# First attention stage with the exponential taken before the transposes of the scores, and loops laid out on fetch blocks

### Which function is being tuned?

```python
h = einsum('bnf,ef->bne', patches, W) + b              # 768 -> 192
x = layernorm(h)
h1 = rmsnorm(x, norm1_w)
q, k, v = h1 @ wq, h1 @ wk, h1 @ wv                    # 8 heads, 64 / 64 / 24 wide
bias = (qr + uk + vr) * scale                          # qr, vr: relative positions
scores = einsum('bihd,bjhd->bhij', q, k) * scale + bias
attn = softmax(scores, axis=-1)
x = einsum('bhij,bjhd->bihd', attn, v) @ wo + bo + x
h = h + (gelu(rmsnorm(x, norm2_w) @ w1 + b1) @ w2 + b2 + x)
xf = layernorm(h); logits = xf @ switch_w + switch_b   # for the experts
```

### Which lines change?

The score tiles are no longer turned before the exponential. VectorE now writes the scores scaled by minus the softmax scale and takes their minimum into `low`; ScalarE takes the exponential in place, for each head and token tile by itself, with that minimum as the bias of its rows; TensorE turns the probabilities by plain transposes, two heads at a time, and VectorE copies them out of PSUM. `flip_top`, `copy_top` and `take_off` are gone. The order of the pieces, the PSUM banks and the half-round in which each piece of an image runs are new on every engine (the last argument of `run` is how many half-rounds after its first an image comes to that piece; before, the load of an image stood one half-round ahead, at -1). Every loop of all four stages gets `head_slot` 0, which puts its first instruction on the start of a fetch block; the body of the first stage's loop covers one more round, and no loop has a hint for its closing branch. Cut to its core:

```diff
-                h.run(send_logits, 3)
-                h.run(send_h1, 2)
-                h.run(send_xf, 2)
-                h.run(band_out_0, 0)
-                h.run(band_out_1, 0)
-                h.run(pos_back_0, 0)
-                h.run(pos_back_1, 0)
+                h.run(band_out_0, 1)
+                h.run(pos_back_0, 1)
+                h.run(band_out_1, 1)
+                h.run(pos_back_1, 1)
+                h.run(send_h1, 4)
+                h.run(send_logits, 4)
+                h.run(send_xf, 4)
...
-            def exps_0(h):
-                im = h.im(1)
-                act.wait_ge(shifted_0, h.done(1))
-                act.activation(pT0[im][:], ps[0:T, 0:4, 0:2 * SEQ], ACT.Exp, scale=DK0 ** -0.5).then_inc(exped_0, 1)
...
+            def exps_0a(h):
+                im = h.im(1)
+                act.wait_ge(maxed_0a, h.done(1))
+                for g in (0, 1):
+                    for c in range(2):
+                        at = slice(c * SEQ, (c + 1) * SEQ)
+                        last = act.activation(s_sb[im][:, g, at], s_sb[im][:, g, at], ACT.Exp, bias=low[im][:, c, g:g + 1], scale=-1.0)
+                last.then_inc(exped_0a, 1)
...
             def copy_band_0(h):
-                im = h.im(0)
-                act.wait_ge(band0_done, h.done(0))
-                act.activation(band[im][:, 0:4, :], ps[0:T, 1:5, 0:2 * BAND], ACT.Copy).then_inc(band0_copied, 1)
+                im = h.im(1)
+                act.wait_ge(band0_done, h.done(1))
+                act.activation(band[im][:, 0:4, :], ps[0:T, 2:6, 0:2 * BAND], ACT.Copy).then_inc(band0_copied, 1)
...
-                h.run(features_f, 3)
-                h.run(features_1, 2)
-                h.run(exps_0, 1)
-                h.run(gelu_b, 2)
-                h.run(gelu_a, 2)
+                h.run(exps_1b, 2)
+                h.run(exps_1a, 2)
+                h.run(copy_queries, 1)
+                h.run(copy_band_0, 1)
+                h.run(copy_band_1, 1)
+                h.run(load_x, 0)
+                h.run(features_1, 3)
+                h.run(copy_keys, 1)
+                h.run(features_o, 2)
+                h.run(features_f, 4)
+                h.run(exps_0b, 1)
+                h.run(exps_0a, 1)
+                h.run(gelu_a, 3)
+                h.run(gelu_b, 3)
                 h.run(features_x, 0)
-                h.run(load_x, -1)
-                h.run(exps_1, 1)
-                h.run(copy_band_0, 0)
-                h.run(copy_queries, 0)
-                h.run(copy_band_1, 0)
-                h.run(features_o, 1)
-                h.run(copy_keys, 0)
-
...
-            def flip_top_0(h):
-                t = h.image(1)
-                im = h.im(1)
-                pe.wait_ge(h0_done, h.done(0))
-                if h.edge and t == 63:
-                    pe.wait_ge(maxed_0b, h.done(1))
-                for c in range(2):
-                    last = pe.transpose(ps[:, 5, c * T:(c + 1) * T], top[im][:, c, :], ident[0:T, 0:T])
-                last.then_inc(top_flipped_0, 1)
...
             def turn_0a(h):
-                t = h.image(1)
-                im = h.im(1)
-                if h.edge and t == 0:
-                    pe.wait_ge(maxed_0a, h.done(1))
+                im = h.im(1)
+                pe.wait_ge(probs_copied_0b, h.done(1))
+                pe.wait_ge(exped_0a, h.done(1))
                 for g in (0, 1):
                     for cj in range(2):
                         for ci in range(2):
-                            pe.matmul(ps[0:T, g, cj * SEQ + ci * T:cj * SEQ + (ci + 1) * T],
-                                      s_sb[im][:, g, ci * SEQ + cj * T:ci * SEQ + (cj + 1) * T], ident[0:T, 0:T],
-                                      is_transpose=True, start=(cj == 0 and ci == 0), stop=False)
+                            last = pe.transpose(ps[0:T, 0 + g - 0, cj * SEQ + ci * T:cj * SEQ + (ci + 1) * T],
+                                                s_sb[im][:, g, ci * SEQ + cj * T:ci * SEQ + (cj + 1) * T], ident[0:T, 0:T])
+                last.then_inc(turned_0a, 1)
...
-            def take_off_0(h):
-                im = h.im(1)
-                pe.wait_ge(top_copied_0, h.done(1))
-                for g in range(4):
-                    last = pe.matmul(ps[0:T, g, 0:2 * SEQ].rearrange("p (c n) -> p c n", c=2), minus[32 * g:32 * g + 1, :],
-                                     spread(topT[im][32 * g:32 * g + 1, :], 1, 2), start=False, stop=True)
-                last.then_inc(shifted_0, 1)
...
+                h.run(pos_queries, 1)
+                h.run(turn_1b, 2)
+                h.run(turn_1a, 2)
+                h.run(bands_0, 1)
+                h.run(values_0, 2)
+                h.run(values_1, 2)
+                h.run(flip_x1, 3)
+                h.run(bands_1, 1)
+                h.run(keys, 1)
+                h.run(flip_out, 2)
+                h.run(values_in, 1)
+                h.run(flip_f, 4)
+                h.run(flip_o, 2)
+                h.run(scores_0b, 1)
                 h.run(scores_0a, 1)
-                h.run(scores_0b, 1)
-                h.run(switch, 3)
+                h.run(project, 2)
                 h.run(embed, 0)
-                h.run(flip_x1, 2)
+                h.run(turn_0b, 1)
+                h.run(up_a, 3)
+                h.run(switch, 4)
                 h.run(turn_0a, 1)
-                h.run(flip_top_0, 1)
-                h.run(turn_0b, 1)
-                h.run(up_b, 2)
-                h.run(take_off_0, 1)
-                h.run(up_a, 2)
+                h.run(up_b, 3)
+                h.run(scores_1b, 1)
+                h.run(scores_1a, 1)
                 h.run(flip_x, 0)
-                h.run(values_0, 1)
-                h.run(scores_1a, 1)
-                h.run(scores_1b, 1)
-                h.run(down, 2)
-                h.run(flip_top_1, 1)
-                h.run(turn_1b, 1)
-                h.run(turn_1a, 1)
-                h.run(take_off_1, 1)
-                h.run(pos_queries, 0)
+                h.run(down, 3)
                 h.run(queries, 0)
-                h.run(bands_0, 0)
-                h.run(values_1, 1)
-                h.run(flip_f, 2)
-                h.run(flip_out, 1)
-                h.run(bands_1, 0)
-                h.run(keys, 0)
-                h.run(flip_o, 1)
-                h.run(values_in, 0)
-                h.run(project, 1)
-
-            for n in range(-1, 6):
+
+            for n in range(0, 6):
                 half(Half(0, n))
-            with pe.Fori(3, ROUNDS - 1) as i:
+            with nc.Fori(3, ROUNDS, engines=[pe.engine], head_slot={pe.engine: 0}) as i:
                 for n in range(2):
                     half(Half(i, n, edge=False))
-            for n in range(IMAGES - 2, IMAGES + 3):
+            for n in range(IMAGES, IMAGES + 4):
                 half(Half(0, n))
...
             def add_max_0a(h):
-                im = h.im(1)
-                dve.wait_ge(pos0_in[im], 16 * h.rounds(1))
-                dve.wait_ge(scored_0a, h.done(1))
+                t = h.image(1)
+                im = h.im(1)
+                if h.edge and t == 0:
+                    dve.wait_ge(scored_0a, h.done(1))
                 dve.sem_inc(fence, 1)
                 for g in (0, 1):
                     for c in range(2):
                         at = slice(c * SEQ, (c + 1) * SEQ)
                         last = dve.tensor_tensor_reduce(out=s_sb[im][:, g, at], in0=ps[0:T, g, at], in1=pos[im][:, 0 + g, at],
-                                                        scale=1.0, scalar=-3e38, op0=ALU.add, op1=ALU.max,
-                                                        accum_out=top[im][:, c, 32 * g:32 * g + 1])
+                                                        scale=-SOFT, scalar=3e38, op0=ALU.add, op1=ALU.min,
+                                                        accum_out=low[im][:, c, g:g + 1])
                 last.then_inc(maxed_0a, 1)
 
+            def copy_probs_0a(h):
+                im = h.im(1)
+                dve.wait_ge(turned_0a, h.done(1))
+                dve.tensor_copy(pT0[im][:, 0:2, :], ps[0:T, 0:2, 0:2 * SEQ]).then_inc(probs_copied_0a, 1)
+
             def add_max_0b(h):
...
-            def copy_top_0(h):
-                im = h.im(1)
-                dve.wait_ge(top_flipped_0, h.done(1))
-                dve.tensor_copy(topT[im][:], ps[:, 5, 0:SEQ]).then_inc(top_copied_0, 1)
+            def copy_probs_0b(h):
+                im = h.im(1)
+                dve.wait_ge(turned_0b, h.done(1))
+                dve.tensor_copy(pT0[im][:, 2:4, :], ps[0:T, 0:2, 0:2 * SEQ]).then_inc(probs_copied_0b, 1)
...
+                h.run(moments_1, 3)
+                h.run(squares_1, 3)
+                h.run(add_mlp, 4)
+                h.run(spreads_1, 3)
+                h.run(normalise_x1, 3)
+                h.run(copy_pos_queries, 1)
+                h.run(copy_probs_1b, 2)
+                h.run(copy_probs_1a, 2)
+                h.run(sums_f, 4)
```

(193 more changed lines are left out.)

406 lines of the change are left out of this document (195 added, 211 removed).

### What does the profiler show before the change?

How to read it: one execution, slowest core, us unless ns; L and a number is a source line. 1 busy time by engine, 2 the same in 40 slices (tenths; PEclk the granted TensorE clock), 3 DMA queues, 4 the chain that set the end, 5 groups by cost and what they waited for, 6 DMA issues and landing times. The chain is left out here.

```text
span 5814.5 us, 114891 instructions
## 1 busy us (share of the span) xinstructions
PE 5283.8 (91%) x47094; PEld 4435.6 (76%) x47094; DVE 2980.9 (51%) x9926; ACT 1957.4 (34%) x3270; POOL 833.0 (14%) x935
## 2 busy tenths in 40 slices
PE   7999999999999951089997999999999999999998
PEld 6888888888888840056665888888888888888887
DVE  3454444445454546011112666666666666666665
ACT  2343434343443420012221343333333333433333
POOL 0111111111111100700000111111111111111110
PEclk9999999999999965599996999999999999999999
DMA  4434343344434341211110000000000000000000
GB/s 138 116 113 120 109 124 112 116 117 120 118 111 122 111 115 44 60 54 61 58 49 15 12 11 11 11 10 11 10 11 10 11 10 12 9 12 11 10 11 5
DMA packets 268679, 334.33 MB, mean 57 GB/s; under 512 B 46467, under 2 KB 242588, under 8 KB 268594
## 3 DMA queue, kind: packets, MB, share of 16 engines
q1 hardware_dynamic: 239410, 255.28, 15.3%
q10 hardware_dynamic: 14336, 45.98, 2.6%
q0 software_dynamic: 14848, 31.88, 1.7%
HBM read 176.45 MB, written 156.60 MB: 57 GB/s over the span
## 5 line engine op out<-in xcount | busy, mean ns | idle before, releaser
L1834 POOL TENSOR_TENSOR d_rr<-d_vv,d_half_neg 98x2 f32<-98x2 f32 x64 | 44.5, 696 | 1747.4 <-DVE d_vv L2776 1747.4
L1442 ACT ACTIVATE c_gT<-c_ps,c_b 128x512 f32<-128x512 f32 x192 | 121.4, 683 | 471.0 <-PE c_ps L1473 471.0
L1482 PE MATMUL c_ps<-c_w,c_gT 128*128 128x192 f32 x1536 | 258.0, 328 | 16.9 <-ACT c_gT L1442 16.9
L1482 PEld LDWEIGHTS c_ps<-c_w,c_gT 128*128 128x128 f32 x1536 | 248.7, 190 | 27.5 <-issue 27.5
L608 PE MATMUL a_ps<-a_we,a_xin 128*98 128x192 f32 x1536 | 265.4, 330 | 2.3 <-issue 2.3
L608 PEld LDWEIGHTS a_ps<-a_we,a_xin 128*98 128x98 f32 x1536 | 246.2, 166 | 3.3 <-issue 3.0
L1492 DVE COPY c_xT<-c_ps 128x512 f32<-128x512 f32 x32 | 22.1, 692 | 427.9 <-PE c_ps L1455 427.9
L508 ACT ACTIVATE a_bT<-a_ps,a_n 96x196 f32<-96x196 f32 x128 | 46.8, 415 | 487.2 <-PE a_ps L584 487.2
L1469 PE MATMUL c_ps<-c_xT,c_w 128*128 128x512 f32 x384 | 192.3, 624 | 9.1 <-DVE c_xT L1494 9.1
L1454 PE MATMUL c_ps<-held_ident,c_xs 128*128 128x128 f32 x128 | 32.1, 290 | 182.2 <-DMA c_xs<-rows 182.2
L599 PE MATMUL a_ps<-a_eT,a_wk 97*128 97x196 f32 x1024 | 186.9, 336 | 0.0
(11 more groups left out here) (400 smaller groups left out, 13858.8 us busy)
## 6 DMA issues: line engine op xcount, KB each, us to landing
band_rows<-a_band SPq DMA_DIRECT2D x128, 603.3 KB
a_pos<-band_rows SPq DMA_DIRECT2D x128, 600.2 KB
a_xin<-in_x ACTq DMA_DIRECT2D x64, 588.0 KB, 3.7
rows<-a_zero SPq DMA_DIRECT2D x32, 678.0 KB
c_xs<-rows SPq DMA_DIRECT2D x32, 384.0 KB, 3.1
rows<-c_yo POOLq DMA_DIRECT2D x32, 384.0 KB, 2.6
h_rows<-a_h SPq DMA_DIRECT2D x64, 147.0 KB
xf_rows<-a_xf SPq DMA_DIRECT2D x64, 147.0 KB
```

The source lines that it names most:

```text
L1442: act.activation(gT[n % 2][:, m, :], ps[:, UP + at % UPS, :], ACT.Gelu, bias=b1[e2][:, m:m + 1]).then_inc(gelued, 1)
L1482: last = pe.matmul(out, gT[n % 2][:, m, s * 128:(s + 1) * 128], w2[e2][:, m, :], start=(m == 0), stop=(m == M - 1))
L1834: pool.tensor_tensor(rr[im][:], vv[im][:], half_neg[:, 0:2], ALU.pow).then_inc(hm_scaled, 1)
```

### What were the times without the change?

| | before |
|---|---|
| median of three runs | 5816.62 us (5809.69 to 5816.84) |
| the profiled execution's own time | 5816.45 us |
| its span | 5814.5 us |
| TensorE matmul busy | 5283.8 us (91%) |
| VectorE busy | 2980.9 us (51%) |
| ScalarE busy | 1957.4 us (34%) |
| ScalarE exponential of four heads (L497), 98x1568 | 64, mean 1477 ns |
| ScalarE scaled copy out of PSUM (L508), 96x196 | 128, mean 415 ns |

### What did the forecast say?

The prediction took TensorE to bound the first stage. From 5816.6 us it took 129 for the removed pieces, added 20 for thinner first and last rounds and 13 for new waits: 5720 us, range 5680 to 5775.

### Faster or slower?

The kernel now needs 2.5% less time.

The kernel takes 5673.7 us (5665.6 to 5674.5), against 5816.5 us before: a ratio of 0.9754, 95% interval 0.9737 to 0.9771. The forecast was 5720 us, with a range from 5680 us.

A forecast was written before the change was run, and what follows sets the result against it.

The forecast's parts named there:

- TensorE bounds the first stage: First stage: TensorE is busy the whole window, 25 images at 32.0 us each, so work leaving its queue leaves the time.
- The pieces taken out: First stage, TensorE: flips of row maxima (0.17 us) and matmuls subtracting them (0.84 us), twice an image; 129 us saved.
- The new order: First stage, order of pieces: no gain of its own in the sum; only new waits and thinner ends counted.
- New waits: First stage, TensorE: 0.2 us of new waits allowed an image, 13 us added in all.
- The band's trip through memory: First stage: 10 us from the band's copy to first use of the positions, now within one half-round.
- the fear that it would make the kernel slower: First stage: band's trip 2.5 us late in every image, 32.5 us an image, 5870 us; chance of slower 0.07.
- VectorE at about 20 and ScalarE at about 16.6 us an image: First stage: both engines gain work, from 15.7 and 12.9 us, but stay below TensorE's remaining 29.9 us an image.
- thinner first and last rounds: First stage's ends: an image spans five half-rounds where it spanned four; estimated to cost 20 us.
- The loops' alignment: The other loops: small or limited by the same matmuls, their alignment put at nothing.

### Why was the prediction wrong, and what made the time?

The kernel went from 5816.5 to 5673.7 us. The main cause is TensorE's queue in the first stage: it was full before (799.7 of 800 us busy between 900 and 1700 us) and is full after (794.5), and an image holds it for 29.45 us instead of 31.96. Run alone, without waits, the old order takes 31.71 us an image, 29.31 us without the turned maxima and the matmuls that subtract them, and 29.10 us in the new order. So 2.40 us is the work taken out and 0.21 us the order; 0.10 us of that went back to waits. Left in the old order, the same removal brought the whole kernel's image to 29.87 us, a gain of 2.09: there the waits grew by 0.31 us, in the new order of all engines by 0.10. Over 63 images 2.5 us are 157 us. Some 16 us went back at the first stage's end, where executions scatter by some 9 us, and at the entry into the routing loop.

The forecast was faster, by 97 us, and the kernel is faster by 143; the measured time lies 6 us below the range.

- **TensorE bounds the first stage, and work taken from its queue leaves the time.** Right.
- **The pieces taken out are worth 2.0 us an image, 129 us in all.** This is the step that failed, by its size. The forecast took the time from one piece's start to the next one's start. In the queue alone the pieces are worth 2.40 us, 154 us over 64 images: a matmul over a single row also made the transposes ahead of it and the matmul behind it hold the queue longer (0.76 instead of 0.67 us, 1.43 instead of 1.36 us). "TensorEngine Tiling (Array Packing)" of the Trainium skill, section Tiling Modes, says that a change of the tiling mode drains the engine; the trace fits this, with 0.16 to 0.20 us for each such piece, though no run here tells a drain from another cost of the change.
- **The new order was put at nothing, apart from waits.** That failed too: in the queue alone it is worth 0.21 us an image, 13 us in all. Where it comes from was not followed.
- **New waits of 0.2 us an image, 13 us.** Right, at the upper end. TensorE idles 5.55 us in the 27.2 images between 900 and 1700 us, 0.20 us an image, after 0.01 before; in three more executions of the same first stage it was 0.20, 0.09 and 0.08, with 29.48, 29.31 and 29.31 us an image. Measured against the queue alone the waits grew by 0.10 us, from 0.25 to 0.35. The band's trip through memory lasted 10.3 us where 10 had been read, VectorE waits 4.84 us for it, and TensorE's transposes of the probabilities wait those 0.2 us behind it; the fear that it would make the kernel slower did not come true.
- **VectorE at about 20 and ScalarE at about 16.6 us an image.** They have 17.9 and 16.1 us (487.21 and 436.77 us over 27.2 images); nothing hung on it.
- **20 us for thinner first and last rounds.** Too large. The first stage ends 148.6 us earlier; 64 images at 2.5 us would be 160, so the two ends cost about 11 us. Its drain after the last embedding takes 91.2 us, 8.2 more than before, but 82.0 to 90.3 us in three more executions of the same first stage, so part of this is scatter.
- **The loops' alignment is worth nothing.** Compared with the kernel before the number came out right, the last stage takes 2702.2 us and took 2702.7, but by luck, as the reason was wrong. Without the alignment the same kernel takes 5787.0 us, because the code ahead has another length and moves TensorE's loop of the last stage, which alone then costs 122.7 us more. With that one loop put on the start of a block and all others left alone it takes 5655.6 us, and with the loop moved to the 200th instruction of a block 5779.0 us. The kernel before stood well (60 packets of instructions on that queue in all, against 298 to 302 in the three kernels whose last stage was slow) by the accident of what lay ahead of the loop; the alignment keeps what the change would have lost.
- **Entering an aligned loop is not free**, and this was not in the sum. VectorE stopped for 7.58 us ahead of the routing loop's first instruction, while the DMA engines were full, and for 7.53 us in the other kernel with that alignment; in the kernels without it the same place has 0.20 us.

Together these make the 46 us by which the forecast fell short, within a few: 25 from the pieces, 13 from the order, up to 7 from the waits and 9 from the two ends, less the 8 at the routing loop.

On the loop: 800 us of the last stage hold 85 packets of instructions with 1.39 MB, 16.4 KB each, when it stands badly, and none when it stands well. "Runtime: NRT & Kernel Launch" of the Trainium skill, section Instruction fetch mechanics, gives TensorE 128 KiB for instructions, filled in blocks of 16 KiB; an estimate from this page is that eight blocks fit. The trace agrees with the block's size. Nine packets in each round would fit a body that touches one block more than those eight. How many blocks it touches from a good start was not measured, so this part stays an explanation and not a result; that the place of this loop alone decides is shown.

### What carries over to other kernels?

Where one engine's queue is full, price a piece by running the queue with and without it, since its neighbours change too: the two pieces here that use single rows of the array cost 0.16 and 0.20 us more than the time for which they held the queue. When the code ahead of a large loop changes its length, look at the packets of instructions and at idle time by "issue" ahead of the loop's first instruction before judging the change: here 122.7 us of a gain of some 150 us would have been lost in a stage that nobody touched. Place the one loop that needs it; aligning the others brought no gain in these runs, and one of them cost 7 us.

### What was unexpected of the hardware?

With its loop of the last stage on the start of a fetch block, TensorE got no packet of instructions in 800 us of it; with the loop 200 instructions further on, nine came in every round, and TensorE stopped at each back edge, for 1.8 to 2.2 us. The granted clock fell behind every one of these 27 stops, in the round looked at most closely from 1.00 to 0.50, so that the matmuls behind it took 2.98 instead of 1.49 us. A stop of 1.9 us in the mean cost 4.3 us.
